# First attention: probability products of a batch in one group, and their PSUM bank as a second side bank

## The diff under test

`weighted` of batch b - 1 runs for all four groups at step 1 of iteration b, and the probabilities get ten buffers instead of four. Between the copy of `ps_v` at step 1 and the next batch's group, `ps_v` holds the output's two transposes, its projection, and V's second third (`V_BANKS`); K and the other two thirds of V stay in `ps_x`. V's third third moves from step 6 to 5, the output's transposition from 5 to 6; on VectorE the division moves from step 2 to 3, the second lower part of K from 1 to 2, the statistics from 1 to 5.

```diff
@@ -103,6 +103,7 @@
     with ExitStack() as ctx:
         m = Memory(nc, ctx, "a0")
         two, three, four = range(2), range(3), range(4)
+        RING = 10
         wk_raw, wv_raw = m.sb("wk_raw", [P, DC, D]), m.sb("wv_raw", [P, DC, D])
         wk_s = [m.sb(f"wk_s{i}", [P, DC, D], F32R) for i in two]
         wv_s = [m.sb(f"wv_s{i}", [P, DC, D], F32R) for i in two]
@@ -120,7 +121,7 @@
         neg_max = m.sb("neg_max", [S, 2, H])
         m2 = [m.sb(f"m2_{j}", [S, 2, PAIRS], F32R) for j in two]
         mt = [m.sb(f"mt{j}", [2 * PAIRS, S], F32R) for j in two]
-        prob_t = [m.sb(f"prob_t{j}", [P, GW]) for j in four]
+        prob_t = [m.sb(f"prob_t{j}", [P, GW]) for j in range(RING)]
         o_raw = m.sb("o_raw", [P, 4 * S])
         o_inv = m.sb("o_inv", [S, H])
         o_row = m.sb("o_row", [S, H, DK])
@@ -157,8 +158,8 @@
                                "xn_ready", "xt_done", "xg_ready", "qp_done", "q_high", "q_low"))
         q_stored = [m.sem(f"q_stored{j}") for j in two]
         CLEARED = 14
-        V_STEPS = {3: 0, 4: 1, 6: 2}
-        PV_STEPS = {2: 0, 4: 1, 6: 2}
+        V_STEPS = {3: 0, 4: 1, 5: 2}
+        V_BANKS = (ps_x, ps_v, ps_x)
         block = ctx.enter_context(nc.Block())
 
         def exists(b):
@@ -373,7 +374,7 @@
 
             def divide(b):
                 dve.wait_ge(un_done, b + 1)
-                heads = ps_x[0:S, 0:H * VN].rearrange("p (h d) -> p h d", d=VN)
+                heads = ps_v[0:S, 0:H * VN].rearrange("p (h d) -> p h d", d=VN)
                 nc.vector.reciprocal(o_inv[:, :], heads[:, :, DK]).then_inc(inv_ready, 1)
                 dve.wait_ge(inv_ready, b + 1)
                 if b >= 1:
@@ -384,7 +385,7 @@
             def add_out(b):
                 dve.wait_ge(out_done, b + 1)
                 dve.wait_ge(xb_ready, b + 1)
-                nc.vector.tensor_tensor(x[:, b, :], ps_x[0:S, 0:D], x[:, b, :], ALU.add).then_inc(x_ready, 1)
+                nc.vector.tensor_tensor(x[:, b, :], ps_v[0:S, 0:D], x[:, b, :], ALU.add).then_inc(x_ready, 1)
 
             def statistics(b):
                 dve.wait_ge(x_ready, b + 1)
@@ -397,14 +398,14 @@
                     if exists(b + 1):
                         reduce(b + 1, 2 * s)
                         reduce(b + 1, 2 * s + 1)
-                    if s < 2 and exists(b + 2):
-                        k_lower(b + 2, s)
-                    if s == 1 and exists(b - 2):
+                    if s in (0, 2) and exists(b + 2):
+                        k_lower(b + 2, s // 2)
+                    if s == 3 and exists(b - 1):
+                        divide(b - 1)
+                    if s == 5 and exists(b - 2):
                         statistics(b - 2)
                     if s in (3, 7) and exists(b + 1):
                         split_max(b + 1, s // 4)
-                    if s == 2 and exists(b - 1):
-                        divide(b - 1)
 
         @block.scalar
         def _(act):
@@ -462,9 +463,9 @@
 
             def probs(b, s):
                 n = b * PAIRS + s
-                if n >= 4:
-                    act.wait_ge(pv_done, (n - 4) // 2 + 1)
-                nc.scalar.activation(prob_t[n % 4][:, :], ps_g[n % 2][:, G_AT:G_AT + GW], ACT.Exp).then_inc(p_ready, 1)
+                if n >= RING:
+                    act.wait_ge(pv_done, (n - RING) // 2 + 1)
+                nc.scalar.activation(prob_t[n % RING][:, :], ps_g[n % 2][:, G_AT:G_AT + GW], ACT.Exp).then_inc(p_ready, 1)
 
             def copy_out(b):
                 act.wait_ge(pv_done, 4 * b + 4)
@@ -476,7 +477,7 @@
                 act.wait_ge(ot_done, b + 1)
                 if b >= 1:
                     act.wait_ge(out_done, b)
-                nc.scalar.copy(o_t[:, :, :].rearrange("p c s -> p (c s)"), ps_x[:, 0:DC * S]).then_inc(ot_ready, 1)
+                nc.scalar.copy(o_t[:, :, :].rearrange("p c s -> p (c s)"), ps_v[:, 0:DC * S]).then_inc(ot_ready, 1)
 
             def k_upper(b, c):
                 act.wait_ge(k_done, 2 * b + c + 1)
@@ -491,7 +492,7 @@
                     act.wait_ge(pv_done, 4 * (b - 1))
                 rows = min(P, NK - kc * P)
                 nc.scalar.copy(v[b % 2][0:rows, kc, :, 0:DK],
-                               ps_x[0:rows, 0:D].rearrange("p (h d) -> p h d", d=DK)).then_inc(v_ready, 1)
+                               V_BANKS[kc][0:rows, 0:D].rearrange("p (h d) -> p h d", d=DK)).then_inc(v_ready, 1)
 
             for b in range(-2, NB + 1):
                 for s in range(PAIRS):
@@ -511,12 +512,12 @@
                         evacuate_v(b + 1, V_STEPS[s])
                     if s == 2 and exists(b + 3):
                         split_ctx(b + 3)
-                    if s == 5 and exists(b - 1):
+                    if s == 6 and exists(b - 1):
                         copy_transposed(b - 1)
 
         @block.tensor
         def _(pe):
-            side_free = None
+            x_bank_free, v_bank_free = None, None
 
             def project_k(b, c):
                 if c == 0:
@@ -529,7 +530,7 @@
             def project_v(b, kc):
                 rows = min(P, NK - kc * P)
                 for k in range(DC):
-                    ins = split_product(nc, ps_x[0:rows, 0:D],
+                    ins = split_product(nc, V_BANKS[kc][0:rows, 0:D],
                                         [t[:, k, kc * P:kc * P + rows] for t in ctx_s[b % 3]],
                                         [w[:, k, :] for w in wv_s], k == 0, k == DC - 1)
                 ins.then_inc(v_done, 1)
@@ -569,7 +570,7 @@
                 if g == 0:
                     pe.wait_ge(v_ready, KC * (b + 1))
                     if b >= 1:
-                        pe.wait_ge(o_copied, b)
+                        pe.wait_ge(x_ready, b)
                 pe.wait_ge(p_ready, b * PAIRS + 2 * g + 2)
                 for kc in range(KC):
                     rows = min(P, NK - kc * P)
@@ -577,27 +578,27 @@
                         at = kc * 2 * S + j % 2 * S
                         ins = nc.tensor.matmul(ps_v[32 * j:32 * j + VN, g * S:(g + 1) * S],
                                                v[b % 2][0:rows, kc, 4 * g + j, :],
-                                               prob_t[(2 * g + j // 2) % 4][0:rows, at:at + S],
+                                               prob_t[(b * PAIRS + 2 * g + j // 2) % RING][0:rows, at:at + S],
                                                start=(kc == 0), stop=(kc == KC - 1))
                 ins.then_inc(pv_done, 1)
 
             def unstack(b):
                 pe.wait_ge(o_copied, b + 1)
                 for g in four:
-                    ins = nc.tensor.transpose(ps_x[0:S, g * P:(g + 1) * P], o_raw[:, g * S:(g + 1) * S], ident[:, :])
+                    ins = nc.tensor.transpose(ps_v[0:S, g * P:(g + 1) * P], o_raw[:, g * S:(g + 1) * S], ident[:, :])
                 ins.then_inc(un_done, 1)
 
             def transpose_out(b):
                 pe.wait_ge(o_ready, b + 1)
                 rows = o_row[:, :, :].rearrange("p h d -> p (h d)")
                 for c in range(DC):
-                    ins = nc.tensor.transpose(ps_x[:, c * S:(c + 1) * S], rows[:, c * P:(c + 1) * P], ident[0:S, 0:S])
+                    ins = nc.tensor.transpose(ps_v[:, c * S:(c + 1) * S], rows[:, c * P:(c + 1) * P], ident[0:S, 0:S])
                 ins.then_inc(ot_done, 1)
 
             def project_out(b):
                 pe.wait_ge(ot_ready, b + 1)
                 for c in range(DC):
-                    ins = nc.tensor.matmul(ps_x[0:S, 0:D], o_t[:, c, :], wo[:, c, :], start=(c == 0),
+                    ins = nc.tensor.matmul(ps_v[0:S, 0:D], o_t[:, c, :], wo[:, c, :], start=(c == 0),
                                            stop=(c == DC - 1))
                 ins.then_inc(out_done, 1)
 
@@ -636,7 +637,7 @@
             ins.then_inc(bo_done, 1)
             pe.wait_ge(w_low, 2)
             pe.wait_ge(q_low, DC * QG)
-            side_free = (bo_ready, 1)
+            x_bank_free = (bo_ready, 1)
             for b in range(-2, NB + 1):
                 for s in range(PAIRS):
                     if s == 1 and exists(b):
@@ -648,9 +649,8 @@
                     if exists(b):
                         scores(b, s)
                     if s == 1 and exists(b - 1):
-                        weighted(b - 1, 3)
-                    if s in PV_STEPS and exists(b):
-                        weighted(b, PV_STEPS[s])
+                        for g in four:
+                            weighted(b - 1, g)
                     if exists(b + 1):
                         if s == 0:
                             pe.wait_ge(k_high_stacked[(b + 1) % 3], HIGH_STACKED * ((b + 1) // 3 + 1))
@@ -659,25 +659,28 @@
                         for_max(b + 1, 2 * s)
                         for_max(b + 1, 2 * s + 1)
                     if s < 2 and exists(b + 2):
-                        pe.wait_ge(*side_free)
+                        pe.wait_ge(*x_bank_free)
                         project_k(b + 2, s)
```

(29 more changed lines are left out.)

## What the kernel has to compute

```python
def _L0_xattn_ref(Q, K, V, ...):          # Q = layernorm(x), K = V = ctx
    q, k, v = _split_heads(Q @ Wq.T + bq), _split_heads(K @ Wk.T + bk), _split_heads(V @ Wv.T + bv)
    scores = jnp.einsum('bhqd,bhkd->bhqk', q, k) * scale
    attn = jax.nn.softmax(scores, axis=-1)
    ctx = jnp.einsum('bhqk,bhkd->bhqd', attn, v)
    return ctx.transpose(0, 2, 1, 3).reshape(B, S, H * Dk) @ Wo.T + bo

x = x + _L0_xattn_ref(_layernorm(x), ctx, ctx, ...)
```

## Where the time went without the edit

| | before |
|---|---|
| time, median of 3 (lowest to highest) | 2588.68 us (2580.16 to 2593.66) |
| profiled execution: time / span in the trace | 2588.28 / 2586.5 us |
| TensorE matmul (PE) busy / weight load (PEld) busy, of the span | 91% / 81% |
| VectorE (DVE) / ScalarE (ACT) / GpSimd (POOL) busy, of the span | 64% / 45% / 46% |
| granted TensorE clock, mean over the span | 0.947 |
| one reduction of a maximum on VectorE (L352) | 526 ns, 512 of them |

### Profiler output for the unedited kernel

One profiled execution on the slowest core, in us unless ns is written; L12 is line 12 of the kernel. 1 busy time (PEld: TensorE's weight loads), 2 busy tenths in 40 slices (PEclk: granted clock), 3 DMA queues, 4 the chain that ended last, 5 costly groups with the idle time before them and its releaser, 6 DMA issues. The chain is left out here.

```text
span 2586.5 us, 52464 instructions
## 1 busy us (share of the span) xinstructions
PE 2359.2 (91%) x18157; PEld 2098.7 (81%) x18157; DVE 1663.5 (64%) x3971; ACT 1167.0 (45%) x2328; POOL 1201.7 (46%) x1175
## 2 busy tenths in 40 slices
PE   3699999997269995999999999869999999999999
PEld 2488888886269994888888888769999999999998
DVE  5477777776558873677677766565555555555555
ACT  2355555554147762555555555423333333333332
POOL 4254444443510004878777777533433343333343
PEclk9799999997579997999999999779999999999999
DMA  4555455442256743333333332000000000000001
GB/s 132 125 122 119 113 119 114 113 102 101 84 178 226 241 172 105 80 74 78 79 76 78 78 75 68 23 19 13 19 12 18 12 18 12 18 12 15 16 12 51
DMA packets 140219, 201.84 MB, mean 78 GB/s; under 512 B 43850, under 2 KB 121362, under 8 KB 134418
## 3 DMA queue, kind: packets, MB, share of 16 engines
q1 hardware_dynamic: 120530, 163.72, 23.3%
q0 software_dynamic: 19520, 35.91, 5.0%
HBM read 106.49 MB, written 23.59 MB: 50 GB/s over the span
## 5 line engine op out<-in xcount | busy, mean ns | idle before, releaser
L2021 POOL TENSOR_TENSOR e_hid_s<-e_hid,e_hid_s 128x512 fp32r<-128x512 f32 (+1 forms) x231 | 271.2, 1174 | 548.7 <-ACT e_hid_s L2080 548.7
L2049 DVE TENSOR_TENSOR e_hid<-e_sg,e_ps_u 128x512 f32<-128x512 f32 (+1 forms) x231 | 145.7, 631 | 379.9 <-ACT e_sg L2073 320.7
L880 POOL TENSOR_SCALAR a_prob<-a_prob,a_row_inv 100x361 f32<-100x361 f32 x256 | 307.1, 1201 | 135.3 <-DVE a_row_inv L929 127.8
L2033 DVE SCALAR_TENSOR_TENSOR all_acc<-e_ps_d,e_wt,all_acc 128x256 f32<-128x256 f32 x825 | 343.1, 476 | 1.2 <-PE e_ps_d L61 1.2
L352 DVE TENSOR_REDUCE a_neg_max<-a_ps_e 100x1 f32<-100x361 f32 x512 | 248.1, 526 | 69.3 <-PE a_ps_e L565 68.7
L2080 ACT CAST e_hid_s<-e_hid 128x512 fp32r<-128x512 f32 (+1 forms) x231 | 132.9, 575 | 339.3 <-DVE e_hid L2049 225.3
L61 PE MATMUL a_ps_x<-a_ctx_s,a_wk_s 128*128 128x362 f32 x1152 | 245.7, 350 | 24.7 <-DMA all_lower<-in_lower 18.5
L61 PE MATMUL a_ps_x<-a_wv_s,a_ctx_s 128*128 128x256 f32 (+3 forms) x1152 | 245.8, 349 | 7.8 <-DVE a_o_row L381 6.4
L921 DVE TENSOR_REDUCE a_neg_max<-a_ps_s 100x1 f32<-100x361 f32 x256 | 135.8, 531 | 178.3 <-PE a_ps_s L1115 177.2
L1054 ACT ACTIVATE a_prob<-a_ps_s,a_neg_max 100x361 f32<-100x361 f32 x256 | 144.3, 564 | 217.5 <-DVE a_neg_max L921 207.6
L2073 ACT ACTIVATE e_sg<-e_ps_g 128x512 f32<-128x512 f32 (+1 forms) x231 | 127.7, 553 | 241.2 <-PE e_ps_g L61 241.2
(11 more groups left out here) (225 smaller groups left out, 5128.8 us busy)
## 6 DMA issues: line engine op xcount, KB each, us to landing
w_w<-in_w SPq DMA_DIRECT2D x40, 1024.0 KB, 6.7
a_ks<-a_kl SPq DMA_DIRECT2D x256, 90.5 KB
a_ks<-a_kt_s SPq DMA_DIRECT2D x256, 90.2 KB, 3.1
a_ctx<-in_ctx POOLq DMA_DIRECT2D x32, 361.0 KB, 3.6
a_ks<-a_kt_s POOLq DMA_DIRECT2D x128, 90.2 KB, 2.8
a_ctx<-in_ctx SPq DMA_DIRECT2D x32, 361.0 KB, 3.4
a_qs<-q_parts SPq DMA_DIRECT2D x96, 100.0 KB, 4.1
fe_w<-in_we SPq DMA_DIRECT2D x17, 384.0 KB, 3.0
```

Source lines behind the costliest of these rows:

```text
L880: nc.gpsimd.tensor_scalar(prob[n % 6][:, 0:NK], prob[n % 6][:, 0:NK], row_inv[:, b % 2, h:h + 1], None, ALU.mult).then_inc(n_ready, 1)
L2021: nc.gpsimd.tensor_tensor(hid_s[q][1][:, 0:cols], hid[q][:, 0:cols], hid_s[q][0][:, 0:cols].bitcast(F32), ALU.subtract).then_inc(hid_low, 1)
L2033: nc.vector.scalar_tensor_tensor(acc[:, t, :], ps_d[k][:, 0:D], wt[p][:, t:t + 1], acc[:, t, :], ALU.mult, ALU.add).then_inc(acc_ready, 1)
L2049: nc.vector.tensor_tensor(hid[q][:, 0:cols], sg[q][:, 0:cols], ps_u[q][:, 0:cols], ALU.mult).then_inc(hid_ready, 1)
```

## A guess before measuring

TensorE was taken to set the pace of the first attention's loop; 0.45 + 0.4 - 0.3 = 0.55 us over 31 batches, 17 us, less 1.5, led from 2588.7 to 2573 us, with 2556 to 2596 holding it 8 times in 10.

## Timing with the edit

The kernel needs nearly the same time, 0.45% less.

The kernel takes 2573.62 us (median of six, 2570.86 to 2578.44) against 2584.99 us for the kernel before (six runs): ratio 0.9955, 95% interval 0.9934 to 0.9976. That is 11.4 us less.

A forecast was written before the change was run, and what follows sets the result against it.

The forecast's parts named there:

- One group saves three seams, 0.45 us: First attention's loop on TensorE: joining four groups of probability products removes three seams of an estimated 0.15 us, 0.45 a batch.
- The second bank removes two waits; half of their 0.8 us counts, 0.4: Weight loads on TensorE no longer wait for the division and the output's addition; half counted because overlapped with streaming.
- The two terms were simply added: Per batch, the seams' 0.45 us and the second bank's 0.4 us were summed as independent gains.
- VectorE, starved in step 1, gives back 0.3 us when V's second projection waits for the division at step 4: VectorE starves over 2 us, then bunches work at step 3; V's second projection waits about 0.3 us a batch.
- The rival of 1.4 us a batch: VectorE becomes the pacer, adding 1.4 us of waits a batch, not 0.3; time near 2607 us; slower was given 0.17.
- The last batch has its whole group behind the loop, about 1.5 us once: After the first attention's loop, the last batch's products run uncovered, a single loss of about 1.5 us.
- Nothing else is given back: The sum held no losses besides VectorE's 0.3 us a batch and the last batch's 1.5 us.
- The sum: 0.55 us a batch over 31 batches is 17 us, less 1.5: about 15.5 us off 2588.7, 2573 us.

## Looking back

### Why the time was forecast well, and which steps were not

**Main cause of the measured outcome.** An undisturbed batch of the first attention got 1.05 us shorter on TensorE (15.68 to 14.63 us), by the grouping, the second bank and the jobs moved with them. But the group now stands ahead of K's second half, so that the stacking of K goes out later, and the small load of the maxima into the rows beside Q lands later (2.1 us after its issue in the median, before 1.6); it is also issued later, 2.36 us ahead of step 0 instead of 3.50, and step 0 waits for it in an irregular part of the batches. A batch in the mean is 0.71 us longer than an undisturbed one (15.34 against 14.63), 17 us over 24 batches, of which about 10 are matmuls idle for that load. What is left of the gain, 0.34 us over 31 batches, is 10.5 us of the measured 11.4.

The steps of TensorE, from the start of the scores of one to that of the next, without the probability products, in one batch of each trace. In the second column the work that the change moved between steps stands where it stands after (V's third third 0.72 us from step 6 to 5, the transposes 0.12 from 5 to 6, and the scores that are 0.20 slower behind them from 6 to 7):

| step | before | before, moved | after | difference |
|---|---|---|---|---|
| 0 | 2.19 | 2.19 | 1.80 | -0.39 |
| 1 | 1.91 | 1.91 | 1.91 | 0.00 |
| 2 | 1.19 | 1.19 | 1.01 | -0.18 |
| 3 | 2.24 | 2.24 | 2.02 | -0.22 |
| 4 | 1.55 | 1.55 | 1.53 | -0.02 |
| 5 | 0.89 | 1.49 | 1.45 | -0.04 |
| 6 | 1.70 | 0.90 | 0.76 | -0.14 |
| 7 | 1.38 | 1.58 | 1.94 | +0.36 |
| products | 2.62 | 2.62 | 2.21 | -0.41 |
| sum | 15.67 | 15.67 | 14.63 | -1.04 |

- *One group saves three seams, 0.45 us.* Near, perhaps under-sized: the products fell by 0.41 us, and the steps that lost a group (2, 4, 6) by 0.34 more. No run tells whether these 0.34 us belong to the seams, since the bank changed in the same steps. The Trainium skill, page "TensorEngine Tiling (Array Packing)", section "Key Properties", says that a change of tiling mode drains TensorE; the products are 128x32 tiles between 128-wide matmuls, and their 0.41 us agree with it.
- *The second bank removes two waits; half of their 0.8 us counts, 0.4.* Step 0 (the output's addition) and step 3 (the division) lost 0.61 us: somewhat more, though the table cannot tell the banks from the jobs moved between the steps.
- *The two terms were simply added.* Wrong as a way of reasoning. With the grouping alone, on one side bank, the kernel took 2601.94 us, 0.66% more than before, and a batch 16.52 us. The four groups had covered the hand-overs of the single bank; without them the output's first transposes waited 0.6 us for VectorE to have read K. The second bank and the moved jobs turn a loss of 0.84 us a batch into the gain; no run has the second bank alone.
- *VectorE, starved in step 1, gives back 0.3 us when V's second projection waits for the division at step 4.* The size was near, the place wrong. Step 4 lost nothing: that projection starts 0.37 us after the products before it, where V's third third needs 0.33. The 0.36 us are lost at step 7, where the products for the maxima wait for reductions after two short steps (1.45 and 0.76 us). With the division moved back to step 2 the shortest batch was 14.76 us instead of 14.61, so the division's place did not hold an undisturbed batch back. Whether it counts in the kernel's time stays open (ratio 0.994, interval 0.9923 to 0.9957, against 0.9955, 0.9934 to 0.9976). The rival of 1.4 us a batch, VectorE as the pacer, did not come: the waits of the products for the maxima on its reductions rose from 6.7 to 12.6 us between 200 and 580 us, over some 24 batches.
- *The last batch has its whole group behind the loop, about 1.5 us once.* Near: the last distance between two transpositions of the output grew from 5.90 to 7.24 us, by 1.34.
- *Nothing else is given back.* This step failed, and it was the largest term: 0.71 us a batch, most of it waits for late transfers. The forecast followed the side bank and VectorE, and not the chain from K's second half over ScalarE, VectorE and GpSimd to the DMAs. From the start of K's second half to the next step 0 there were 11.92 us before and 9.71 us after. With K's second half put ahead of the group there were 12.14 us, and the waits for the load between 200 and 580 us fell from 28.5 to 5.0 us. With the grouping alone K stood behind the group too, but the batch was longer, there were 11.17 us, and the waits were 4.1 us. That K's place behind the group, in the shorter batch, makes the load late is thereby shown. It does so by the load's landing and not by its issue: with K first the load went out 2.27 us ahead of step 0, against 2.36 in the changed kernel, but the stacking of K's upper half began 10.26 us ahead instead of 7.92, and the load landed in 1.6 us in the median instead of 2.1. The kernel as a whole did not gain by it (2577.44 us, ratio 0.9987 against 0.9955), since K then waited 0.52 us for its bank in nearly every batch.
- *What in that chain is late.* Not one transfer alone. With the load issued ahead of the context's split the waits were 18.7 us and the time 2566.5 us (ratio 0.993, its interval overlapping that of the change); the same swap in the kernel before changed nothing (ratio 1.0002). With the load left out from the fifth batch on, 18 of 24 batches took less than 14.75 us, but four of the others then waited for K's stacking, and the mean stayed at 15.07 us.
- *The sum.* 2573 us was forecast and 2573.62 measured, by errors that cancel, which is luck: the gain of an undisturbed batch was nearly twice the forecast 0.55 us, an unforeseen loss took two thirds of it, and the kernel before took 2584.99 us over six runs where the forecast started from 2588.7. The measured gain of 0.45% (interval 0.24 to 0.66) lies within 0.5%, to which the forecast gave 0.29, and not over it, to which it gave 0.54.

Open: why the load takes 1.5 us to land in one batch and up to 4.7 in another. No run separated the queues or took single transfers away, apart from the maxima's load. Two of the waits have a nearer cause: the one at 317.20 us in the changed kernel and the only one with K first follow a stall of GpSimd of 2.81 us within K's stacking. The kernel before has it too (2.80 us) and did not wait, with its longer lead. What stalls GpSimd there, no row shows.

### What to carry to other kernels

Where work is moved ahead of a producer in the same engine's order, follow that producer through every later engine to its DMA, and compare the time left until the consumer with the transfers' longest landing, not their median: here 2.2 us less lead turned an even batch into one that varies from 14.6 to 18.1 us. Gathering small pieces of work can take away what hid other waits, so ask of each piece what ran under it. Two parts of a change need not add: the grouping alone lost 0.66%, the whole change gained 0.45%.

### What the runs showed of the hardware

A wait at step 0 can cost more than itself. After the wait of 1.68 us that ended at 483.61 us TensorE's granted clock was at its lower level, 1.2 GHz, in the windows of the changed kernel (the column after POOL's is the clock):

```profile
478.00:483.50 5.50, 3.90 (x25) 2.98 (x23) 3.94 (x10) 2.68 (x7) 3.10 (x4) 1.00 0.81 201
483.50:486.00 2.50, 2.39 (x9) 2.37 (x10) 0.97 (x2) 0.67 (x1) 0.00 (x0) 0.50 1.16 161
...
488.00:490.00 2.00, 2.00 (x80) 1.85 (x72) 0.21 (x1) 0.55 (x2) 1.76 (x3) 1.00 0.06 11
```

K's first half took 2.01 us there, against some 1.15 at the full clock, and that batch was the longest, 18.06 us. After the longer wait of 2.29 us that ended at 317.20 us the clock stayed at 1.00, and with K first it was at the lower level from 320 to 324 us, after a wait of 2.28 us that ended at 319.22 us. So the length of the wait alone does not tell when it falls.

The small load of the maxima (3.1 KB) took longer from issue to landing the closer it went out to SyncE's stacking of K, eight transfers of 90 KB issued over some 5.5 us. In one batch of each it was issued 0.86 us behind the end of those issues in the kernel before, 0.06 us behind it after, and 2.43 us behind it with K first; the medians over each trace were 1.6, 2.1 and 1.6 us. With the load ahead of the context's split it went out 0.73 us ahead of that end (327.29 us), and the median was 2.5 us. The Trainium skill, page "DMA: Bandwidth & Descriptors", section "Queues, rings and completion order", says that a DMA engine takes the queues that it has work for in turn, a packet at a time; a small transfer that lands later beside large ones agrees with that, but no run here tells the queues apart.
